# A four-layer decoder kernel: the last layer's cross attention scored in four row groups at once, and its scan attention's preparation spread over three engines

## The diff under test

In the scan attention, the first bfloat16 part of the 96x512 B and C rows is cast from PSUM by ScalarE; VectorE's copy to SBUF is left out and its next step reads PSUM. For the second chunk, the two steps of the correction `d` and the product `dtx` go from VectorE to GpSimd.

In the cross attention a pair of fills is now worked on together: a keyed step issues four matmuls, one in each group of 32 array rows, into four PSUM banks, where it issued two into banks 0 and 1. Each keyed step is followed by two exponentials. The values go to banks 0 and 1, the transposed heads to banks 2 and 3, and the next pair's first keyed step waits until both of those are read (`oS_ready`, `cat_ready`).

```diff
@@ -2429,6 +2429,7 @@
         yield
         act.wait_ge(*s.at("dbc_in_psum", 1))
         act.activation(dbc[:, :], ps(1)[0:R, :], ACT.Copy).then_inc(*s.up("dbc_ready"))
+        act.activation(part[:, :], ps(2)[0:96, :], ACT.Copy).then_inc(*s.up("first_part"))
         yield
         act.wait_ge(*s.at("dt_in_psum", C))
         for c in range(C):
@@ -2469,13 +2470,22 @@
         norm.wait(g)
         ln.pool_steps.link(g.tensor_tensor(x, x, bc(w("a3_bout"), NT), ALU.add))
         g.tensor_tensor(x, x, norm.xn[:, :, :], ALU.add).then_inc(*s.up("residual_added"))
+
+        yield
+        g.wait_ge(*s.at("e_ready", 2))
+        ln.pool_steps.link(g.tensor_scalar(d[:, 1, :], e[:, 1, :], 1.0, -1.0, ALU.add, ALU.add))
+        g.tensor_tensor(d[:, 1, :], e[:, 1, :], d[:, 1, :], ALU.subtract).then_inc(*s.up("lost_ready"))
         for n in range(NS):
             for c in range(C):
                 i = C * n + c
+                if i == 1:
+                    yield
+                    g.wait_ge(*s.at("dt_ready", 2))
+                    ln.pool_steps.link(g.tensor_tensor(dtx[:, 1, :], dt[:, 1, :], xs[:, 1, :], ALU.mult))
                 yield
                 g.wait_ge(*s.at("bn_ready", n + 1))
-                if n == 0:
-                    g.wait_ge(*s.at("dtx_ready", c + 1))
+                if i == 0:
+                    g.wait_ge(*s.at("dtx_ready", 1))
                 if i >= 3:
                     g.wait_ge(*s.at("scanned", i - 2))
                 g.tensor_tensor(u[:, i % 3, :], dtx[:, c, :], bn[:, n % 2, :], ALU.mult).then_inc(*s.up("u_ready"))
@@ -2495,30 +2505,31 @@
                                    op0=ALU.add, op1=ALU.mult).then_inc(*s.up("xs_ready"))
 
         yield
-        v.wait_ge(*s.at("dbc_in_psum", 1))
-        st.step(v.tensor_copy(bc3, ps(2)[0:96, :]))
-        st.link(v.tensor_copy(part[:, :], ps(2)[0:96, :]))
-        st.link(v.scalar_tensor_tensor(out=bc3, in0=part[:, :], scalar=w("a3_parts", 0, 1)[0:96, :], in1=bc3, op0=ALU.mult, op1=ALU.add))
+        v.wait_ge(*s.at("first_part", 1))
+        st.link(v.scalar_tensor_tensor(out=bc3, in0=part[:, :], scalar=w("a3_parts", 0, 1)[0:96, :], in1=ps(2)[0:96, :],
+                                       op0=ALU.mult, op1=ALU.add))
         st.link(v.tensor_copy(part[:, :], bc3))
         v.scalar_tensor_tensor(out=parts[:, :], in0=part[:, :], scalar=w("a3_parts", 1, 2)[0:96, :], in1=bc3,
                                op0=ALU.mult, op1=ALU.add).then_inc(*s.up("parts_ready"))
 
+        yield
+        v.wait_ge(*s.at("e_ready", 1))
+        st.link(v.tensor_scalar(d[:, 0, :], e[:, 0, :], 1.0, -1.0, ALU.add, ALU.add))
+        st.link(v.tensor_tensor(d[:, 0, :], e[:, 0, :], d[:, 0, :], ALU.subtract))
         for c in range(C):
             yield
-            v.wait_ge(*s.at("e_ready", c + 1))
-            st.link(v.tensor_scalar(d[:, c, :], e[:, c, :], 1.0, -1.0, ALU.add, ALU.add))
-            st.link(v.tensor_tensor(d[:, c, :], e[:, c, :], d[:, c, :], ALU.subtract))
-        for c in range(C):
-            yield
             v.wait_ge(*s.at("ln_ready", c + 1))
+            if c == 1:
+                v.wait_ge(*s.at("lost_ready", 1))
             st.link(v.tensor_tensor(logs[:, c, :], logs[:, c, :], d[:, c, :], ALU.add))
             yield
             v.wait_ge(*s.at("z_ready", c + 1))
             v.scalar_tensor_tensor(out=dt[:, c, :], in0=z[:, c, :], scalar=0.0, in1=logs[:, c, :], op0=ALU.max, op1=ALU.add)\
              .then_inc(*s.up("dt_ready"))
-            yield
-            v.wait_ge(*s.at("dt_ready", c + 1))
-            v.tensor_tensor(dtx[:, c, :], dt[:, c, :], xs[:, c, :], ALU.mult).then_inc(*s.up("dtx_ready"))
+            if c == 0:
+                yield
+                v.wait_ge(*s.at("dt_ready", 1))
+                v.tensor_tensor(dtx[:, 0, :], dt[:, 0, :], xs[:, 0, :], ALU.mult).then_inc(*s.up("dtx_ready"))
         for n in range(NS):
             for c in range(C):
                 i = C * n + c
@@ -2565,7 +2576,7 @@
     vt = sb("vt", [S2, D])
     va = sb("va", [S2, 2, H, 32])
     mp = sb("mp", [P, NT, 2, R, 32])
-    ex = sb("ex", [S2, 4, 2, T])
+    ex = sb("ex", [S2, 2, R, T])
     oS = sb("oS", [P, 2, T])
     rden = sb("rden", [P, NT * R])
     parts = sb("parts", [P, NT, R, 8])
@@ -2578,8 +2589,8 @@
 
     def fill(n):
 
-        i, e, a = n // 4, n // 2 % 2, n % 2
-        return i, e, a, 8 * i + 4 * e + a
+        i, a, e = n // 4, n // 2 % 2, n % 2
+        return i, a, e, 8 * i + 4 * e + a
 
     def tensor(pe):
         enter.early(pe)
@@ -2614,50 +2625,52 @@
                 last = pe.transpose(ps(i)[:, tile(t)], mp[:, t, i, :, :].rearrange("p r c -> p (r c)"), w("ident"))
             last.then_inc(*s.up("maxima_in_psum"))
 
-        def keyed(g):
-
-            i, e, a, _ = fill(g // 2)
-            yield
-            if g == 0:
+        def keyed(k, half):
+
+            i, a = k // 2, k % 2
+            yield
+            if k == 0 and half == 0:
                 pe.wait_ge(*s.at("maxima_ready", 2))
+            elif half == 0:
+                pe.wait_ge(*s.at("oS_ready", 2 * k))
+                pe.wait_ge(*s.at("cat_ready", 2 * k))
             else:
-                pe.wait_ge(*s.at("exp_done", g))
-            for b in range(2):
-                last = pe.matmul(ps(b)[0:S2, :], km[group[2 * e + b], i, 2 * a + g % 2, :], ops[group[2 * e + b], i, :], start=True, stop=True)
+                pe.wait_ge(*s.at("exp_done", 4 * k + 2))
+            for r in range(R):
+                last = pe.matmul(ps(r)[0:S2, :], km[group[r], i, 2 * a + half, :], ops[group[r], i, :], start=True, stop=True)
             last.then_inc(*s.up("keyed_in_psum"))
 
-        def apply(n):
-            h = fill(n)[3]
-            yield
-            pe.wait_ge(*s.at("exp_done", 2 * n + 2))
-            if n >= 1:
-                pe.wait_ge(*s.at("oS_ready", n))
+        def apply(k, e):
+            h = 8 * (k // 2) + 4 * e + k % 2
+            yield
+            pe.wait_ge(*s.at("exp_done", 4 * k + 3 + e))
             for b in range(2):
                 for half in range(2):
-                    last = pe.matmul(ps(3)[group[2 * b + half], :], va[:, half, h + 2 * b, :], ex[:, (2 * n + half) % 4, b, :],
-                                     start=True, stop=True)
+                    last = pe.matmul(ps(e)[group[2 * b + half], :], va[:, half, h + 2 * b, :], ex[:, half, 2 * e + b, :], start=True, stop=True)
             last.then_inc(*s.up("applied"))
 
         def heads(n):
 
             yield
             pe.wait_ge(*s.at("oS_ready", n + 1))
-            if n >= 1:
-                pe.wait_ge(*s.at("cat_ready", n))
             for t in range(NT):
-                last = pe.transpose(ps(2)[:, tile(t)], oS[:, n % 2, tile(t)], w("ident"))
+                last = pe.transpose(ps(2 + n % 2)[:, tile(t)], oS[:, n % 2, tile(t)], w("ident"))
             last.then_inc(*s.up("heads_in_psum"))
 
-        for n in range(FILLS + 1):
-            if n < FILLS:
-                yield from keyed(2 * n)
-            if n >= 1:
-                yield from apply(n - 1)
-            if n < FILLS:
-                yield from keyed(2 * n + 1)
-            if n >= 1:
-                yield from heads(n - 1)
-        yield from norm.tensor(pe, ps(3), norm.to_come)
+        for k in range(FILLS // 2):
+            yield from keyed(k, 0)
+            yield from keyed(k, 1)
+            for e in range(2):
+                yield from apply(k, e)
+            for e in range(2):
+                if e == 0:
+
+                    yield
+                    pe.wait_ge(*s.at("exp_done", 4 * k + 4))
+                yield from heads(2 * k + e)
+        yield
+        pe.wait_ge(*s.at("cat_ready", FILLS - 1))
+        yield from norm.tensor(pe, ps(2), norm.to_come)
         yield
         pe.wait_ge(*s.at("cat_ready", FILLS))
         for t in range(NT):
@@ -2685,18 +2698,17 @@
             act.wait_ge(*s.at("applied", n + 1))
             if n >= 2:
                 act.wait_ge(*s.at("heads_in_psum", n - 1))
-            act.activation(oS[:, n % 2, :], ps(3), ACT.Copy).then_inc(*s.up("oS_ready"))
-
-        for g in range(2 * FILLS):
-            yield
-            act.wait_ge(*s.at("keyed_in_psum", g + 1))
-            if g >= 4 and g % 2 == 0:
-                act.wait_ge(*s.at("applied", g // 2 - 1))
-            act.activation(ex[:, g % 4, :, :], banks(0, 2)[0:S2, :, :], ACT.Exp, scale=scale).then_inc(*s.up("exp_done"))
-            if g % 2 == 0 and g >= 2:
-                yield from copy_out(g // 2 - 1)
-        yield from copy_out(FILLS - 1)
-        yield from norm.scalar(act, ps(3), norm.to_come)
+            act.activation(oS[:, n % 2, :], ps(n % 2), ACT.Copy).then_inc(*s.up("oS_ready"))
+
+        for k in range(FILLS // 2):
+            for half in range(2):
+                for e in range(2):
+                    yield
+                    act.wait_ge(*s.at("keyed_in_psum", 2 * k + half + 1))
```

(6 more changed lines are left out.)

## The program it belongs to

```python
# l3 attention: a selective scan over 16 states and 256 channels
dbc = jnp.einsum('ble,ep->blp', x, x_proj_w)
dt_r, Bm, Cm = jnp.split(dbc, [R, R + N], axis=-1)
dt = jax.nn.softplus(jnp.einsum('blr,re->ble', dt_r, dt_proj_w) + dt_proj_b)
...
dA = jnp.exp(dt_t[..., None] * A)
h = dA * h + dt_t[..., None] * B_t[:, None, :] * x_t[..., None]
y = jnp.einsum('ben,bn->be', h, C_t)
...
# l3 cross attention: 16 heads, each the difference of two softmaxes
a1 = jax.nn.softmax(logits_1, axis=-1)
a2 = jax.nn.softmax(logits_2, axis=-1)
diff_weights = a1 - lam * a2
attn_output = jnp.einsum('bhts,bhsd->bhtd', diff_weights, v)
```

## The kernel as it stood

| what | value |
|---|---|
| median of three runs | 2274.02 us |
| the profiled execution, its time / its span | 2271.46 us / 2269.7 us |
| TensorE, VectorE, ScalarE, GpSimd: busy share of the span | 82%, 71%, 44%, 28% |
| the four l3 attention units, VectorE's preparation per row: copy, cast, three further steps of the parts | 0.67, 0.68, 0.75, 0.42, 0.75 us |
| the same, per 512-column chunk: the correction's two steps, the added correction, dt, dtx | 0.42, 0.69, 0.68, 0.69, 0.69 us |
| GpSimd's product `u`, mean of 128 | 1.50 us |
| VectorE's four normalising steps of line 592: at 1642 us a like group (line 523) / at 1649 us, GpSimd busy beside it | 1.12 us / 2.86 us |
| the cross attention's exponentials, first to last start | 2036.6 to 2188.3 us |
| one exponential of 77x1024 / one copy of 128x512, on ScalarE | 1.02 / 0.60 us |
| exponentials of one fill alone, start to start of the next fill's first (2046.5 to 2051.25) | 4.7 us |

### Its profile

The page is one execution under the profiler, slowest core; times in us unless marked ns, Lnnn a source line. Parts: engine busy times, 40 slices in busy tenths (PEclk is TensorE's granted clock), DMA queues, the critical chain, the costliest instruction groups (busy, mean ns, idle before and its releaser), DMA issues. The chain is left out here.

```text
span 2269.7 us, 31071 instructions
## 1 busy us (share of the span) xinstructions
PE 1858.6 (82%) x11250; PEld 1064.2 (47%) x11250; DVE 1619.4 (71%) x3582; ACT 1009.9 (44%) x1680; POOL 626.4 (28%) x564
## 2 busy tenths in 40 slices
PE   4778888879888989999998777778876686689974
PEld 2445554637363333477776556555522232243431
DVE  5666858676768879743637887884489979984656
ACT  1225545464643462743334444442364364326552
POOL 0002414242332020100003555530156627631000
PEclk8979999999997685999999888886778887789965
DMA  4001303040302000000000000000000000000000
GB/s 174 1 0 34 74 20 88 5 104 2 91 18 95 1 1 1 1 33 1 1 1 1 1 1 1 1 1 1 0 0 0 0 0 0 1 1 1 1 1 19
DMA packets 19223, 44.18 MB, mean 19 GB/s; under 512 B 5323, under 2 KB 7935, under 8 KB 18047
## 3 DMA queue, kind: packets, MB, share of 16 engines
q1 hardware_dynamic: 19071, 42.20, 6.6%
HBM read 17.02 MB, written 1.05 MB: 8 GB/s over the span
## 5 line engine op out<-in xcount | busy, mean ns | idle before, releaser
L2397 PE MATMUL lane_banks<-l_attn_lane_hc,base 128*128 128x512 f32 x256 | 167.4, 768 | 85.5 <-DVE l_attn_lane_hc L2539 85.2
L2481 POOL TENSOR_TENSOR l_attn_lane_u<-l_attn_lane_xp,l_attn_lane_bn 128x512 f32<-128x512 f32 x128 | 188.3, 1501 | 123.7 <-ACT l_attn_lane_bn L2452 110.0
L605 POOL TENSOR_SCALAR lane_next_rstd<-lane_next_mv 128x4 f32<-128x4 f32 x48 | 11.9, 249 | 672.5 <-DVE lane_next_mv L582 672.5
L2530 DVE TENSOR_TENSOR_SCAN l_attn_lane_h<-l_attn_lane_da,l_attn_lane_u 128x512 f32<-128x512 f32 x128 | 191.7, 1542 | 1.4 <-PE lane_banks L2399 1.0
L1732 ACT ACTIVATE l_ffn_lane_hT<-lane_banks,weights 128x512 f32<-128x512 f32 x128 | 87.9, 687 | 141.6 <-PE lane_banks L1686 141.0
L1778 DVE SCALAR_TENSOR_TENSOR l_ffn_lane_eo<-lane_banks,l_ffn_lane_sel,l_ffn_lane_eo 128x128 f32<-128x128 f32 x224 | 63.0, 344 | 105.2 <-PE lane_banks L1708 104.7
L2397 PEld LDWEIGHTS lane_banks<-l_attn_lane_hc,base 128*128 128x128 f32 x256 | 57.6, 241 | 159.1 <-DVE l_attn_lane_hc L2539 123.5
L1530 ACT ACTIVATE l_attn_lane_ex<-lane_banks 128x512 f32<-128x512 f32 x160 | 84.1, 668 | 98.0 <-PE lane_banks L1444 97.3
L1708 PEld LDWEIGHTS lane_banks<-weights,l_ffn_lane_hT 128*128 128x128 f32 x1024 | 119.8, 192 | 16.1 <-issue 12.4
L1708 PE MATMUL lane_banks<-weights,l_ffn_lane_hT 128*128 128x128 f32 x1024 | 122.8, 276 | 0.9 <-DVE l_ffn_lane_eo L1778 0.9
L2058 POOL TENSOR_TENSOR l_attn_lane_qb<-l_attn_lane_qT,base 128x512 f32<-128x512 f32 x64 | 88.9, 1402 | 63.4 <-PE lane_banks L1946 52.2
(11 more groups left out here) (528 smaller groups left out, 4641.6 us busy)
## 6 DMA issues: line engine op xcount, KB each, us to landing
f_attn_lane_vb<-f_attn_lane_work SPq DMA_DIRECT2D x192, 64.0 KB, 2.0
weights<-packed SPq DMA_DIRECT2D x1, 4564.5 KB, 13.4
f_attn_lane_work<-f_attn_lane_work SPq DMA_DIRECT2D x64, 64.0 KB, 2.0
f_attn_lane_vb<-f_attn_lane_va SPq DMA_DIRECT2D x8, 512.0 KB, 4.6
f_attn_lane_vb<-f_attn_lane_va SPq DMA_DIRECT2D x8, 384.0 KB, 5.9
weights<-packed SPq DMA_DIRECT2D x1, 2320.0 KB, 8.0
weights<-packed SPq DMA_DIRECT2D x1, 2091.0 KB, 13.8
weights<-packed SPq DMA_DIRECT2D x1, 1263.0 KB, 5.7
```

What stands on the lines that cost most here:

```text
L2397: pe.matmul(ps(2 + c), w("ident"), hc[:, c, :], start=(n == 1), stop=(n == NS)).then_inc(*s.up("state_added"))
L2481: g.tensor_tensor(u[:, i % 3, :], dtx[:, c, :], bn[:, n % 2, :], ALU.mult).then_inc(*s.up("u_ready"))
L2530: v.tensor_tensor_scan(h[:, c, :], da[:, i % 3, :], u[:, i % 3, :], 0.0, ALU.mult, ALU.add).then_inc(*s.up("scanned"))
```

## Expected

The prediction took VectorE to bound the scan attention and TensorE the cross attention while both lanes fill. It summed 2274 - 6 (scan attention) + 0 (cross attention) = 2268 us, range 2249 to 2284 us.

## On the chip

Run time stayed within half a per cent, down by 0.31%.

The kernel after takes 2265.51 us (median of six runs, 2260.68 to 2267.89) where the kernel before takes 2274.07 us (six runs, 2268.57 to 2274.35). The ratio is 0.9969, with a 95% interval of 0.9958 to 0.9980: 8.6 us less. That is 3.6 us less than the profiled execution before (2271.46 us), so the two profiles show less than half of the difference of the medians.

What follows compares the result with a forecast made beforehand.

Steps and rivals of the forecast that it cites:

- The forecast's size for a keyed step: Cross attention: keyed scores in four row groups should take TensorE about 1.1 us for what took 1.9 us.
- The stage comes out even: Cross attention: 6 us less from both lanes filling at once, 7 us more from pairs filled alone, so no net change.
- eight lone pairs: Cross attention: eight pairs of fills done by one lane alone lose 0.9 us each, 7 us more.
- A lone pair: Cross attention: a pair filled by one lane alone, draining before the next, takes some 10.4 us against 9.5 us before.
- The joint filling: Cross attention: 3.1 us per fill when both lanes fill, for about half of 32 fills, 16 x 0.4 = 6 us less.
- About half, 6 us, should be left: Scan attention: of 12.6 us VectorE work removed over four rows, about 6 us should shorten the kernel.
- VectorE is the limit: Scan attention: VectorE bounds the stage, being busy for 132 of 140 us.
- GpSimd as the forecast's cost of the moved work: Scan attention: moved steps cost GpSimd about 4 us per row; beside them four VectorE steps stretch from 1.12 to 2.86 us.
- The way in which it could have ended slower: Cross attention: both lanes' drains coincide, pairs take 13 us against 11.75; with the VectorE gain eaten, 2274 + 10 = 2284 us.

## Review

### Why the total came out right and its split did not

The forecast was 2268 us (2249 to 2284) and 2265.5 us were measured, but its two terms were the wrong way round: it had 6 us less from the scan attention and nothing from the cross attention; the scan attention gave nothing and the cross attention all of it. That two misses of opposite sign nearly cancelled is luck.

**The main cause of the 8.6 us is that four keyed matmuls now run at once in four groups of 32 array rows.** With the new cross attention alone the kernel took 2262.2 us against 2269.5 us, the ratio of the whole change. With the same order of work but the four matmuls squeezed into two row groups it took 2285.9 us: the four groups are worth 23.7 us. The other side of the change costs 16.4 us of that: fills in pairs, with all four banks drained before the next pair, in the order that the planner makes of them; no run takes these apart. The forecast's size for a keyed step (the matmuls that give two fills' scores for one softmax), 1.1 us for what took 1.9 us, was right (1.10 and 1.94 us). The Trainium skill states the mechanism in "TensorE: Matmul & The Clock Gate", Part 3: matmuls whose operands lie in different row groups run concurrently in the array. The trace agrees: eight instructions of 0.6 us each end 1.10 us after the first began.

**"The stage comes out even" failed in the count of pairs that a lane fills alone.** The forecast was that filling by both lanes at once saves 6 us, and that eight pairs of fills done by one lane alone lose 7 us. It kept the eight lone pairs of the kernel before and had them lose 0.9 us each. A lone pair was worse than thought (13.4 us from its first exponential to the next pair's; the forecast had 10.4, though its terms add up to 10.3; before 9.5), with the other lane's score steps standing in its gaps on TensorE. But only about four pairs are left alone. The later lane begins its fills at about the same time as before (2056 us before, 2058 after), when the earlier lane has done two of its eight fills, not four; and one pair, not two, is left to the later lane at the end. The stretches at the end of each couple of units, with the later lane alone, fell from 23.6 and 28.7 us to 20.1 and 20.0, while the stretches ahead of them grew by only 0.7 and 2.0 us. Some 5 us of this go with TensorE's granted clock, and no run separates them: before, the last stretch ran mostly at 0.50 with TensorE 8.9 of 10 us busy (2180 to 2190 us) and took 5.1 us more than the first, at 1.00; after, the clock is as low there (0.51), TensorE is busy for 7.5 of 10 us, and the last stretch takes no longer than the first. The joint filling was sized well: two fills take 6.38 us in this timeline of ScalarE in after, 3.19 us per fill where 3.1 was forecast and 3.5 measured before.

```profile
2070.12 1.93 ACT L2708 ACTIVATE l_xattn_lane_ex<-lane_banks 77x1024 f32<-77x1024 f32 x2 [0.74 <-PE lane_banks L2640]
...
2073.36 1.93 ACT L2708 ACTIVATE l_xattn_lane_ex<-lane_banks 77x1024 f32<-77x1024 f32 x2 [0.43 <-PE lane_banks L2640]
...
2076.50 1.93 ACT L2708 ACTIVATE l_xattn_lane_ex<-lane_banks 77x1024 f32<-77x1024 f32 x2 [0.74 <-PE lane_banks L2640]
```

**"About half, 6 us, should be left" of VectorE's 12.6 us in the scan attention failed: nothing was left.** From the end of layer 2 to the last scan attention took 390.7 us after and 388.7 us before. VectorE's busy time in the stage did fall by 5.9 us, the half that was forecast, but its idle time rose by 7.9 us. The stage windows (length, busy us and instructions of TensorE, its weight loads, VectorE, ScalarE and GpSimd, then the granted clock), before:

```profile
1638.90:2027.60 388.70, 278.94 (x646) 111.37 (x646) 353.91 (x425) 173.78 (x271) 209.74 (x155) 0.80 0.00 0
```

and after:

```profile
1641.60:2032.30 390.70, 269.17 (x646) 107.12 (x649) 348.01 (x408) 177.48 (x276) 228.56 (x167) 0.82 0.00 0
```

The step that failed is "VectorE is the limit", read from a stretch in which both lanes scan. Where one lane prepares, VectorE waits for ScalarE: three kinds of such waits add up to 25.1 us of the stage after and 18.5 us before, 6.6 of the 7.9 us by which its idle time rose. ScalarE's planned order got worse: the plan now puts the other lane's exponential between the two gate sigmoids, with a table load of 1.28 us at each change. ScalarE's timeline in the second lane's preparation, before:

```profile
1652.18 1.28 ACT L2423 ACT_TABLE_LOAD   x1
1653.48 1.27 ACT L2423 ACTIVATE l_attn_lane_sg<-lane_banks,weights 128x512 f32<-128x512 f32 x2
1654.76 1.28 ACT L2460 ACT_TABLE_LOAD   x1
```

and after:

```profile
1654.88 1.28 ACT L2423 ACT_TABLE_LOAD   x1
1656.17 0.69 ACT L2423 ACTIVATE l_attn_lane_sg<-lane_banks,weights 128x512 f32<-128x512 f32 x1
1656.88 1.28 ACT L2461 ACT_TABLE_LOAD   x1
1658.17 0.72 ACT L2461 ACTIVATE l_attn_lane_da<-l_attn_lane_dt,a 128x512 f32<-128x512 f32 x1
1658.91 1.28 ACT L2423 ACT_TABLE_LOAD   x1
1660.21 0.69 ACT L2423 ACTIVATE l_attn_lane_sg<-lane_banks,weights 128x512 f32<-128x512 f32 x1
1660.91 1.28 ACT L2461 ACT_TABLE_LOAD   x1
```

The kernel before ran both sigmoids after one load, and VectorE's first product of that lane began 19.9 us after layer 2's end, here 24.5 us after it. With the two sigmoids kept together the whole change took 0.9937 of the time before and the stage 384.2 us, with those waits back at 17.4 us; the sigmoids joined without the new scan attention gave 0.9965 and 389.1 us, no more than the new cross attention alone. So the saving exists, and the changed code hides it behind ScalarE's order: with the sigmoids together VectorE is busy 7.0 us less in the stage than before (346.9 and 353.9 us) and waits no longer for ScalarE. Of the whole, it is some 6 us, as forecast; that kernel also has four table loads fewer than the kernel before, and how much of the 6 us they are stays open. The Trainium skill's "ScalarE: Activation LUTs", Table sets, says to batch activations by table set. The runs agree: the stage has 19 loads in 390.7 us after, 17 in 388.7 us before and 13 in 384.2 us with the sigmoids joined.

**GpSimd as the forecast's cost of the moved work was half right.** The forecast had the moved steps cost GpSimd about 4 us per row and stretch VectorE's. They took 5.2 us per row; the first took 2.38 us where VectorE took 0.42 us. But they aren't what ate the gain: with them back on VectorE, and the cast on ScalarE and the new cross attention kept, the gain was gone (0.9996 of the time before against 0.9969). That they pay for themselves isn't shown, since in that kernel the lanes also drifted apart and the last row was alone for 40.6 us at a granted clock of 0.75, against 26.6 us at 0.99.

**The way in which it could have ended slower was named too narrowly.** The forecast had the two lanes' drains falling on each other, 10 us more. The new scan attention with the old cross attention took 2296.4 us, 27 us more than before. 23 us of it lie in the second couple of cross attention units, where TensorE's granted clock fell from 1.00 to 0.50. The whole change keeps 1.00 there, up to 2180 us.

### What to carry to other kernels

Matmuls with 32 rows of contraction were worth spreading over all four row groups and banks in a stage that TensorE bounds, even though the order of work had to drain for it; when you price such a drain, count anew how much of the stage two streams share. Where a planner orders the engines by assumed costs, taking work off one engine also moves the others' work: look at what ScalarE's table loads do, and keep activations of one set in one piece. Compare a wait with the same wait before, and add up all waits for one engine: the largest kind of wait for ScalarE after, 12.9 us in sum, had been 12.8 us before. A right total proves no term of its sum: run the parts alone.

### What was not expected of the hardware

TensorE's granted clock depends on more than the code of the stage: with identical cross attention code and TensorE as busy, it stayed at 1.00 until after 2160 us in the kernel before and fell to 0.50 between 2120 and 2130 us with only the scan attention changed, doubling a keyed step of four instructions from 1.08 to 1.95 us. No run isolates what sets this off.

GpSimd's addition of two constants (128x512, one input) took 2.38 us, longer than its subtraction of two tensors of that shape (1.27 us).
